# The dense layer of a linear attention with its operands on two halves of the partitions, and the epsilon of four normalisations as a column of the product

### What is the reference?

```python
h = x                                             # layer 0, feed-forward; W = dequantised + low rank
for blk in range(3):
    y = _layernorm(h @ W[2*blk].T + bias[2*blk], g, b)      # eps 1e-5
    y = gelu(y) @ W[2*blk+1].T + bias[2*blk+1]
    h = y + h
# layer 1, attention
qh = _split_heads(_layernorm(q @ wq, ln_gamma, ln_beta))    # eps 1e-6, 16 heads of 8
q_prime = relu(qh) + EPS_K                                  # EPS_K = 1e-6
k_prime = (relu(kh) + EPS_K) * em
kv = einsum('bhnd,bhne->bhde', k_prime, vh)
z = 1.0 / (einsum('bhnd,bhd->bhn', q_prime, k_prime.sum(axis=-2)) + EPS_K)
att = einsum('bhnd,bhde,bhn->bhne', q_prime, kv, z)
att = att.reshape(bsz, -1, D_MODEL)               # no transpose: a row is (head, 16 tokens x 8 elements)
out = _layernorm(att @ dense_w + dense_b, ln_gamma, ln_beta)
# layer 1, feed-forward: 8 experts, the two best of each token kept
```

### What was edited?

- The dense layer puts element i on partitions 0 to 63 and element i + 4 on partitions 64 to 127, with the 64 tokens of one sequence on each half. AS has four parts, not eight; the products are eight again, four parts times two sequences, each with weights of 128 partitions by 64 columns and its result on 64 partitions. The folded weight dense_w has 4 x 128 columns, not 8 x 128; one block of its matmuls, the second, and its copy on ScalarE are gone, and its input in memory is half as large.
- For that, both norm and attention are computed on both halves: in place of two matmuls of 16 columns and two of 128 there are four of 16 and four of 64. The constant parts change in shape alike.
- For y1, y2, q1 and dense the epsilon is no bias operand of the square any more. A matmul of one column (`eps_column`) writes it as column 128 (256 for q1) of the product, and the square sums one element more. rx, and with it the odd products, are 258 wide, not 257.
- centered_w1(0) moves ahead of the transpose of q1, centered_w1(1) ahead of the dense products. ScalarE copies the first ahead of its table load and the second behind that, both ahead of the square of dense. One matmul on zeros in the wait for q1T goes; in the wait for x4 there are five, not three.

```diff
+SUM_EPS = {"y1": FFN_EPS, "y2": FFN_EPS, "q1": FFN_EPS * LA_EPS, "dense": LA_EPS}
...
-IDLE = dict(x1=6, q1T_sb=1, x4=3, x4T=1)
+IDLE = dict(x1=6, x4=5, x4T=1)
...
-B_DW = (6, 0)
+B_DW = 6
...
-B_W1C = (1, 3)
+B_W1C = (0, 1)
 GATE0 = NCHUNK * 128
-RXW = 2 * D + 1
+RXW = 2 * D + 2
...
-        epsmat = sb("epsmat", [128, S])
-        mean_cols = sb("mean_cols", [128, NH])
+        epsmat = sb("epsmat", [128, 128])
+        mean_cols = sb("mean_cols", [128, NB * NH])
...
-            g.memset(rx[:, 2 * D:RXW], 1.0 / D)
+            g.memset(rx[:, 2 * D:2 * D + 1], 0.0)
+            g.memset(rx[:, 2 * D + 1:RXW], 1.0 / D)
...
-            g.memset(eps_q1[:], float(np.sqrt(FFN_EPS * LA_EPS / (2 * D))))
-            g.memset(eps_dense[:], float(np.sqrt(LA_EPS / D)))
+            for i, eps in enumerate(SUM_EPS.values()):
+                g.memset(eps_col[:, i:i + 1], float(np.sqrt(eps * D)) / (D * EPS_K))
...
+            def eps_column(b, at, name):
+
+                i = list(SUM_EPS).index(name)
+                pe.matmul(ps[:, b, at:at + 1], epsmat[:], eps_col[:, i:i + 1], start=False, stop=False)
...
-            def dense_weights(hf):
+            def dense_weights():
 
                 for i in range(HALF):
-                    last = pe.matmul(ps[:, B_DW[hf], D * i:D * i + D], dense_wt[:, HALF * hf + i, :], center[:], start=True, stop=True)
+                    last = pe.matmul(ps[:, B_DW, D * i:D * i + D], dense_wt[:, i, :], center[:], start=True, stop=True)
                 last.then_inc(F["dense_w"], 1)
...
             centered_row(bank(B_Y[1]), m("fb")[:, 2:3])
+            eps_column(B_Y[1], D, "y1")
             pe.matmul(bank(B_Y[1]), hT[:, 0, :], fold[:, 1, :], start=False, stop=False)
...
             centered_row(bank(B_Y[2]), m("fb")[:, 4:5])
+            eps_column(B_Y[2], D, "y2")
             pe.matmul(bank(B_Y[2]), hT[:, 1, :], fold[:, 2, :], start=False, stop=False)
             pe.matmul(bank(B_Y[2]), gT[:, 0, :], prod[:, 1, :], start=False, stop=False)
...
             queries(gT[:, 0, :], odd[:, 0, :], start=True)
+            eps_column(B_Q1, 2 * D, "q1")
...
+            def centered_w1(u):
+                pe.matmul(ps[:, B_W1C[u], 0:GATE0], center[:], ew1[:, 0, GATE0 * u:GATE0 * u + GATE0], start=True, stop=True).then_inc(F["w1c"], 1)
+
+            def kv_part(b, half_):
+
+                return kvx[:, b, 0:D].rearrange("p (h e) -> p h e", e=HD)[:, :, HALF * half_:HALF * half_ + HALF]
+
             pe.wait_ge(M["kvx_sb"], 1)
-            for b in range(NB):
-                pe.matmul(ps[S * b:S * b + S, B_NORM, 0:NH], epsmat[:], mean_cols[:], start=True, stop=False)
-            for b in range(NB):
-                pe.matmul(ps[S * b:S * b + S, B_NORM, 0:NH], epsmat[:], kvx[:, b, D:KVW], start=False, stop=False)
-            for b in range(NB):
-                pe.matmul(ps[S * b:S * b + S, B_ATT, 0:D], epsmat[:], kvx[:, b, 0:D], start=True, stop=False)
-            dense_weights(1)
+            pe.matmul(ps[:, B_NORM, 0:NB * NH], epsmat[:], mean_cols[:], start=True, stop=False)
+            pe.matmul(ps[:, B_NORM, 0:NB * NH], epsmat[:], kvx[:, :, D:KVW], start=False, stop=False)
+            for half_ in range(2):
+                pe.matmul(ps[S * half_:S * half_ + S, B_ATT, 0:NB * S], epsmat[:, 0:S],
+                          kvx[:, :, 0:D].rearrange("p b (h e) -> p b h e", e=HD)[:, :, :, HALF * half_:HALF * half_ + HALF], start=True, stop=False)
+            pe.wait_ge(ld_w1[0], 16)
+            centered_w1(0)
             pe.wait_ge(M["q1n"], 1)
             transpose(bank(B_T), YN[:]).then_inc(F["q1T"], 1)
             centered_row(bank(B_DENSE), m("dense_b"))
-            keep_clock(B_Y[1], "q1T_sb")
+            eps_column(B_DENSE, D, "dense")
             pe.wait_ge(M["q1T_sb"], 1)
-            for b in range(NB):
-                last = pe.matmul(ps[S * b:S * b + S, B_NORM, 0:NH], qT[:, S * b:S * b + S], kvx[:, b, D:KVW], start=False, stop=True)
+            for half_ in range(2):
+                for b in range(NB):
+                    last = pe.matmul(ps[S * half_:S * half_ + S, B_NORM, NH * b:NH * b + NH], qT[:, S * b:S * b + S], kvx[:, b, D:KVW],
+                                     start=False, stop=(b == NB - 1))
             last.then_inc(F["norm"], 1)
-            for b in range(NB):
-                last = pe.matmul(ps[S * b:S * b + S, B_ATT, 0:D], qT[:, S * b:S * b + S], kvx[:, b, 0:D], start=False, stop=True)
+            for half_ in range(2):
+                for b in range(NB):
+                    last = pe.matmul(ps[S * half_:S * half_ + S, B_ATT, S * b:S * b + S], qT[:, S * b:S * b + S], kv_part(b, half_),
+                                     start=False, stop=(b == NB - 1))
             last.then_inc(F["att"], 1)
 
-            def centered_w1(u):
-                pe.matmul(ps[:, B_W1C[u], 0:GATE0], center[:], ew1[:, 0, GATE0 * u:GATE0 * u + GATE0], start=True, stop=True).then_inc(F["w1c"], 1)
-
-            pe.wait_ge(ld_w1[0], 16)
-            centered_w1(0)
+            centered_w1(1)
             pe.wait_ge(M["dense_w_sb"], 1)
-            for e in range(HD):
-                pe.wait_ge(M["att_sb"], e + 1)
-                if e == HALF:
-                    pe.wait_ge(M["dense_w_sb"], 2)
-                last = pe.matmul(bank(B_DENSE), AS[:, e].rearrange("p b h n -> p (b h n)"), dense_w[:, e, :], start=False, stop=(e == HD - 1))
+            for i in range(HALF):
+                pe.wait_ge(M["att_sb"], i + 1)
+                for b in range(NB):
+                    last = pe.matmul(ps[S * b:S * b + S, B_DENSE, 0:D], AS[:, i, b], dense_w[:, i, :], start=False, stop=(i == HALF - 1))
             last.then_inc(F["dense"], 1)
-            centered_w1(1)
             keep_clock(B_R4, "x4")
...
-            def sum_squares(name, src, eps):
+            def sum_squares(name, src):
 
                 i = SUMSQ.index(name)
-                a.activation(square[:, 0:src.shape[1]], src, ACT.Square, scale=float(1 / np.sqrt(D)), bias=eps,
+                a.activation(square[:, 0:src.shape[1]], src, ACT.Square, scale=float(1 / np.sqrt(D)),
                              accum_out=sumsq[:, i:i + 1]).then_inc(M["ln_sumsq"], 1)
...
-            sum_squares("y0", Y0[:], scaled_eps[:])
+            a.activation(square[:, 0:D], Y0[:], ACT.Square, scale=float(1 / np.sqrt(D)), bias=scaled_eps[:],
+                         accum_out=sumsq[:, 0:1]).then_inc(M["ln_sumsq"], 1)
...
-            sum_squares("y1", bank(B_Y[1]), eps_y[:])
+            sum_squares("y1", bank(B_Y[1], D + 1))
...
-            sum_squares("q1", bank(B_Q1, 2 * D), eps_q1[:])
+            sum_squares("q1", bank(B_Q1, 2 * D + 1))
             act.wait_ge(F["q1T"], 1)
             a.activation(qT[:], bank(B_T), ACT.Relu, bias=l("lb"), scale=l("lg")).then_inc(M["q1T_sb"], 1)
-            act.wait_ge(F["dense_w"], 2)
-            a.copy(dense_w[:, HALF:HD, :].rearrange("p e d -> p (e d)"), ps[:, B_DW[1], :]).then_inc(M["dense_w_sb"], 1)
-            a.activation(dummy[:, 2:3], one[0:1], ACT.Silu)
             def w1_copy(u):
                 act.wait_ge(F["w1c"], u + 1)
                 a.copy(w1c[:, GATE0 * u:GATE0 * u + GATE0], ps[:, B_W1C[u], 0:GATE0]).then_inc(M["w1c_sb"], 1)
 
             w1_copy(0)
+            a.activation(dummy[:, 2:3], one[0:1], ACT.Silu)
+            w1_copy(1)
             act.wait_ge(F["dense"], 1)
-            sum_squares("dense", bank(B_DENSE), eps_dense[:])
-            w1_copy(1)
...
-            v.tensor_copy(dense_w[:, 0:HALF, :].rearrange("p e d -> p (e d)"), ps[:, B_DW[0], :]).then_inc(M["dense_w_sb"], 1)
+            v.tensor_copy(dense_w[:].rearrange("p e d -> p (e d)"), ps[:, B_DW, :]).then_inc(M["dense_w_sb"], 1)
...
             dve.wait_ge(F["norm"], 1)
-            link(v.reciprocal(zz[:], bank(B_NORM, NH)))
-            v.tensor_tensor(slot_norm[:], l("token_slot").rearrange("p (b n) -> p b n", b=NB).unsqueeze(2).to_broadcast([TOK, NB, NH, NHI]),
-                            zz[:].unsqueeze(1).unsqueeze(3).to_broadcast([TOK, NB, NH, NHI]), ALU.mult).then_inc(M["slot_norm"], 1)
+            link(v.reciprocal(zz[:], bank(B_NORM, NB * NH)))
+            v.tensor_tensor(slot_norm[:], l("token_slot").unsqueeze(1).to_broadcast([128, NB * NH, NHI]),
+                            zz[:].unsqueeze(2).to_broadcast([128, NB * NH, NHI]), ALU.mult).then_inc(M["slot_norm"], 1)
             dve.wait_ge(M["slot_norm"], 1)
             dve.wait_ge(F["att"], 1)
-            for e in range(HD):
-                v.tensor_tensor(AS[:, e], bank(B_ATT).rearrange("p (h e) -> p e h", e=HD)[:, e].unsqueeze(1).unsqueeze(3).to_broadcast([TOK, NB, NH, NHI]),
+            for i in range(HALF):
+                v.tensor_tensor(AS[:, i].rearrange("p b (h n) -> p (b h) n", n=NHI),
+                                bank(B_ATT).rearrange("p (g i) -> p i g", i=HALF)[:, i].unsqueeze(2).to_broadcast([128, NB * NH, NHI]),
                                 slot_norm[:], ALU.mult).then_inc(M["att_sb"], 1)
...
```

(44 more changed lines are left out.)

### What does the profiler show before the change?

One profiled execution on the slowest core, in us unless ns is written; L12 is line 12 of the kernel. 1 busy time (PEld: TensorE's weight loads), 2 busy tenths in 40 slices (PEclk: granted clock), 3 DMA queues, 4 the chain that ended last, 5 costly groups with the idle time before them and its releaser, 6 DMA issues.

```text
span 54.8 us, 1228 instructions; the slowest of 8 cores (53.9 to 54.8 us)
## 1 busy us (share of the span) xinstructions
PE 49.4 (90%) x427; PEld 39.3 (72%) x427; DVE 27.4 (50%) x99; ACT 21.4 (39%) x59; POOL 19.7 (36%) x68
## 2 busy tenths in 40 slices
PE   2998999998999979989799999789999999999920
PEld 0344758787897958665467487259999999999910
DVE  2032078388928369601315590644845557438630
ACT  4501130189562634555342983316612430430400
POOL 5747718987001783685012000440676000000000
PEclk9999999999999999999999999999999999999998
DMA  0489889999999999998200000000000000000001
GB/s 0 77 195 165 229 275 318 300 315 275 300 296 331 319 319 340 311 321 232 62 0 0 0 0 0 0 0 0 0 0 12 0 6 0 0 0 0 0 0 48
DMA packets 5638, 6.91 MB, mean 126 GB/s; under 512 B 672, under 2 KB 3872, under 8 KB 5632
## 3 DMA queue, kind: packets, MB, share of 16 engines
q1 hardware_dynamic: 5632, 6.84, 43.3%
HBM read 6.77 MB, written 0.07 MB: 125 GB/s over the span
## 4 chain that ended last, share of the span: by engine, by line
PE 69%; ACT 7%; DVE 6%; DMA 4%; POOL 4%; issue 3%; DVEq 0%; ACTq 0%; POOLq 0%
PE ps L690 16%; PE ps L705 10%; PE ps L399 5%; DMA X<-in_x 4%; POOL rstd L285 4%; PE ps L650 4%; PE ps L664 3%; ACT square L741 3%; PE ps L493 2%; PE ps L522 2%; PE ps L546 2%; PE ps L526 2%; PE ps L458 2%; ACT gT L750 2%; PE ps L551 2%
## 5 line engine op out<-in xcount | busy, mean ns | idle before, releaser
L690 PE MATMUL ps<-XT,ew 128*128 128x128 f32 x76 | 9.7, 276 | 0.0
L690 PEld LDWEIGHTS ps<-XT,ew 128*128 128x128 f32 x76 | 9.0, 192 | 0.0
L705 PE MATMUL ps<-ew,am 128*128 128x128 f32 (+1 forms) x48 | 6.7, 278 | 0.0
L285 POOL TENSOR_TENSOR rstd<-sumsq,neghalf 128x1 f32<-128x1 f32 x5 | 2.8, 553 | 9.9 <-ACT square L741 9.9
L705 PEld LDWEIGHTS ps<-ew,am 128*128 128x128 f32 (+1 forms) x48 | 6.0, 191 | 0.1
L409 PE MATMUL ps<-zeros 128*128 128x512 bf16 x11 | 4.3, 516 | 1.0 <-DVE zeros L852 1.0
L999 DVE TENSOR_TENSOR am<-ps,sg 128x384 f32<-128x384 f32 x4 | 2.2, 557 | 3.1 <-PE ps L690 2.9
L285 POOL TENSOR_TENSOR rstd<-mv,neghalf 128x1 f32<-128x1 f32 x5 | 2.8, 558 | 2.2 <-DVE mv L834 2.2
L850 DVE TENSOR_TENSOR YN<-ps,rstd 128x128 f32<-128x128 f32 x3 | 0.9, 292 | 4.5 <-POOL rstd L285 4.5
L409 PEld LDWEIGHTS ps<-zeros 128*128 128x128 bf16 x11 | 1.3, 125 | 2.6 <-issue 1.3
L990 DVE SCALAR_TENSOR_TENSOR X<-ps,wexp,X 128x128 f32<-128x128 f32 x8 | 2.8, 345 | 0.7 <-PE ps L705 0.3
(11 more groups left out here) (225 smaller groups left out, 109.4 us busy)
## 6 DMA issues: line engine op xcount, KB each, us to landing
ew<-in_w SPq DMA_DIRECT2D x4, 384.0 KB, 8.9
ew<-in_w SPq DMA_DIRECT2D x4, 320.0 KB, 7.9
ew<-in_w SPq DMA_DIRECT2D x8, 128.0 KB, 6.2
mlp<-in_mlp SPq DMA_DIRECT2D x1, 521.0 KB, 6.6
dense_wt<-in_dense SPq DMA_DIRECT2D x1, 512.0 KB, 8.7
qw<-in_qw SPq DMA_DIRECT2D x1, 384.0 KB, 5.0
ew<-in_w SPq DMA_DIRECT2D x8, 48.0 KB, 7.5
late<-in_late SPq DMA_DIRECT2D x1, 273.0 KB, 7.4
```

What stands on the lines that cost most here:

```text
L285: return g.tensor_tensor(power(name)[0], src, exponent[:], ALU.pow)
L690: last = pe.matmul(dst, ew1[:, e // 2, at:at + 128], XT[:], start=True, stop=True)
L705: last = pe.matmul(ps[:, B_OE + e % 2, 0:D], am[0:kn_, e % 2, j, :], ew2[0:kn_, e, j, :], start=(i == 0), stop=(i == NCHUNK - 1))
```

### What were the times without the change?

| | |
|---|---|
| time, three runs | 56.01, 56.41, 56.50 us (median 56.41) |
| profiled execution: its own time | 56.51 us |
| its span, slowest core (4) | 54.8 us; the cores 53.9 to 54.8 us |
| granted TensorE clock | 1.000 on seven cores, 0.996 on core 4 |
| busy share of the span | PE 90%, PEld 72%, DVE 50%, ACT 39%, POOL 36% |
| chain that ended last | PE 69%, ACT 7%, DVE 6%, POOL 4%, DMA 4%, issue 3% |

### What happened to the run time?

Change in run time: -1.3%.

The change makes the kernel 1.3% faster: the median is 55.74 us where the kernel before has 56.42 (16 runs each); the ratio is 0.9872 with a 95% interval of 0.9852 to 0.9892. That is 0.7 us less. Some executions of any kernel here take some per cent longer than the rest, and the ratios leave them out. The profiled execution took 55.63 us, its slowest core spans 53.9 us (the cores 53.2 to 53.9), and the granted clock is 0.994 to 1.000.

The account below looks back on a forecast made before the run. It took the kernel to be bound, where the change acts, by one chain mostly through TensorE. Its terms, -0.75 + 0.25 - 0.05 - 0.4 + 0.24 = -0.7 us, led from 56.4 to 55.7 us, range 55.1 to 56.4.

Parts of the forecast that it names:

- The dense products: Dense layer: sixteen products of 64 weight columns, alternating between array halves, take 1.3 us with latency instead of 2.04: -0.75 us.
- VectorE doesn't bind: Dense layer: VectorE writes four parts of the dense operand instead of eight and so doesn't set the pace.
- Norm and attention delay the start: Ahead of the dense products: eight records more each in norm and attention, 0.03 to 0.05 us apiece, cost +0.25 us.
- The removed block of dense weights: At the wait for q1: centered_w1(0) takes the place of the removed block, for at most -0.05 us.
- The bias operand: Squares of y1, y2, q1 and dense: dropping the operand (368 ns against 267 for a copy without operands) gives -0.4 us.
- The columns of y1 and y2: TensorE, epsilon columns: those for y1 and y2 cost 0.12 us each, +0.24; those for q1 and dense lie in waits.
- The way to a slower kernel: Dense products: halves don't overlap, the bias operand is free, it ends at 56.9 us; slower by over 1% had 0.08.

### Why was the prediction right, and which of its terms weren't?

The prediction had 55.7 us, in a range of 55.1 to 56.4, and the kernel takes 55.74. That the sum came so near is in part luck, as the terms below show. The main cause of the gain is the dense layer: put on two halves of the array, its sixteen matmul records take 1.11 us where they took 2.04. With the new dense layer alone the kernel took 0.9881 of the time before (0.9838 to 0.9925), and 0.69 of the 0.82 us that the whole change takes out of the stretch from the transpose of y0 to the first expert matmul; with the epsilon columns alone, and the dense layer of before, the stretch lost 0.12 us.

- **The dense products, 16 records at 0.065 us plus latency, -0.75 us.** Right in the mechanism, short in size: they take 1.11 us, -0.93. The 0.065 us came from a group of four records, of which the first pair's start and the wait behind are a larger part; in a row of sixteen, two interleaved rows at 0.109 us give 0.055 us a record. That side by side is the cause, and not the narrower weights, was shown by the order: with the same eight products in another order, four for one half and then four for the other, they took 1.61 us and the stretch grew by 0.50, and where only one half was at work a record took 0.109 us, beside 0.112 before. The Trainium skill states the mechanism in "TensorEngine Tiling (Array Packing)", Key Properties: "Different tiles can execute LdWeights and Matmul in parallel". The traces here agree, with 1.11 us in alternating order and 1.61 half by half.
- **VectorE doesn't bind.** Right within the dense products, wrong at their start. Within them VectorE writes a part each 0.20 us and two products take 0.22; its four parts end at 32.3 us, the products at 32.99. But the first product starts 0.15 us behind VectorE's first part, before and after, on all cores. The halved number of parts is needed for the gain: eight of them took 1.67 us before, more than the 1.11 of the products.
- **Norm and attention delay the start, +0.25 us.** The size was right, +0.24, the path was wrong, and that is luck. The prediction let TensorE reach the dense products behind the added records of norm and attention and the centred expert weights, without a gap. The path goes through VectorE: norm's records take 0.42 us, not 0.29, and the reciprocal behind them 0.36, not 0.26, as it has 32 elements a partition and not 16. From the first record of norm to the first dense product it is 1.63 us, not 1.40. The 0.03 us more of attention are not on this path, and the 0.08 us between the centred weights and the first dense product are part of the wait for VectorE.
- **The removed block of dense weights, at most -0.05 us.** It gave nothing: the transpose of q1 starts 9.13 us into the stretch before and after. The centred expert weights that take the block's place need 0.84 us, not 1.09, but the constant products of norm and attention, which are not in the prediction's sum, need 0.86 and not 0.61 (from 27.84 to 28.45 us before, from 27.85 to 28.71 after). With the new dense layer alone the normalised q1 is ready 0.05 us ahead of that transpose, so that path is as long.
- **The bias operand, four times 0.1 us, -0.4.** Right: the square falls from 368 to 280 ns, and without operands and columns the stretch is 0.36 us shorter than with operands. The Trainium skill gives about 93 ns for each such operand in "ScalarE: Activation LUTs", What ACT_TABLE_LOAD costs; 368 - 280 is 88 ns here.
- **The columns of y1 and y2, 0.12 us each, +0.24.** The sum was right, +0.23, the split was wrong. What failed is the price of one narrow matmul, read off the last such row before the experts as 0.12 us. Its cost shows in two rows: itself 0.12, and the matmul behind it 0.33 and not 0.22 us. So the column of y2, in an unbroken run, costs 0.22 us: without it alone the stretch is 16.73 us, without all four columns 16.72, with them 16.95. And the column of y1, which was to cost as much, costs nothing, because the product behind it waited for a gelu all the same. Two errors of 0.1 us cancelled.

By the measured terms: -0.93 + 0.24 - 0.36 + 0.23 = -0.82 us, the stretch's own difference; the prediction had -0.7, and the times, with their interval, -0.6 to -0.8.

The way to a slower kernel, that the halves don't overlap in real products, didn't come about: the records overlap from the first pair on.

### What carries over to other kernels?

Where a matmul's weights fill 128 columns and its contraction can be split by partitions otherwise, products of 64 columns whose results lie alternately on the lower and the upper 64 partitions take half the time (1.11 for 2.04 us), but only in alternating order: the same products half by half took 1.61. An operand moved from ScalarE to TensorE saves 0.09 us where the square lies on the path, and costs 0.22 us where TensorE is in an unbroken run; look for a wait of TensorE (here the one for the gelu) and put the extra matmul there. A small matmul is priced by the row behind it too, not by its own row alone. And a chain of waits can leave out the engine that sets a start: here it named TensorE, while VectorE's first part came 0.15 us ahead of the first dense product in every kernel. A distance that stays the same over all kernels and cores points to what releases an instruction.

### What did the runs show of the hardware?

- A matmul with one moving column and weights of 128 by 128 in f32 costs as much as one with 128 moving columns: 0.22 us in a run without waits, and the chain gives each of them 0.22 to 0.23 us there.
- Half by half, the records of the second half began before those of the first had all begun: up to 7 records in a window of 0.2 us around the turn, 4 at the begin and the end. That TensorE takes a matmul for the other half ahead of waiting ones is the reading of these counts; the trace doesn't tell which record belongs to which half.
- A change between weights of 128 and of 64 columns leaves a gap. The constant product of the attention takes 0.37 us behind matmuls of 128 columns and took 0.26 behind matmuls of 64. In the record starts of the kernel after, 0.21 us lie between the last record of 128 columns and the first of 64 (28.070, 28.276 us), where records of 128 columns follow each other in 0.11 (27.958, 28.070 us). The Trainium skill states in "TensorEngine Tiling (Array Packing)", Key Properties, that a change of the tiling mode drains TensorE. The gaps agree with that; no run here isolates them.
- TensorE starts 0.05 us behind the instruction that releases it where one wait stands ahead of its matmul (the norm product behind qT, on all cores), and 0.14 to 0.15 us where two waits stand in a row (the first dense product; the product behind the first gelu; the first matmul with the centred weights behind XC). No run takes one of two waits away, so that the second wait is the cause is not shown.
